# Six spread buffers instead of five in the first layer of a two-layer graph network, and its additions moved by one or two tiles

## The chip, the cores and the metric

The kernel runs on one core of a Trainium2 chip. The metric is the device time of one execution in microseconds. Five engines work beside each other: TensorE (PE, with its weight loads shown apart as PEld), VectorE (DVE), ScalarE (ACT), GpSimd (POOL) and SyncE (SP). They meet only through semaphores that the program increments and waits for.

## The reference

A graph has 12500 nodes with 32 features each and 212500 edges (`src`, `dst`), sorted by `dst`. Two layers follow each other, each with a residual and a layer norm:

```
deg = segment_sum(1, dst);  dinv = where(deg > 0, rsqrt(deg), 0)
x = layernorm(x + segment_sum(x[src] * dinv[src] * dinv[dst], dst))      # first layer
h = relu(edge_attr_32 @ W1 + b1);  w = h @ W2 + b2                        # per edge
m = messages(x[src], edge_attr_4, w)                                      # tensor products, 32 wide
x = layernorm(x + segment_sum(m, dst) + x @ si)                           # second layer
```

The change touches the first layer alone, which sums rows of x, scaled by `dinv`, over the edges that end in each node.

## The kernel before

The edges lie in 1664 tiles of 128 edges. Two ways of summing share them in the first layer:

- 49 *chunks* of 16 tiles are gathered. POOL issues sixteen indirect DMAs for a chunk (L515) into one of two buffers, DVE makes the chunk's one-hots (`one_hots`, L1099), PE multiplies rows by one-hots (`window_sums`, L708), and DVE adds the two result windows to `sumT_all` (`add_gathered`, L1254), at places that it loads into registers first (`load_bases`, L1106).
- The other 880 tiles are counted, in 80 *units* of 11 tiles. For tile i DVE writes two one-hot matrices (`spread_tile`): a small one, `ohlow`, from the low seven bits of the source index (L1209, 128 columns), and a wide one, `spread`, from its high part and the node's place (L1211, 1092 columns). PE multiplies the two into a ring of two PSUM slots of three banks each (`count_tile`, L751, three matmuls per tile), ACT copies the counts to SBUF (L556), except for tile 5 of each unit, which DVE copies (L1218). When a unit is full, PE multiplies its counts by a table of all nodes' scaled rows (`apply_counts`, L766, 98 matmuls, done in ten shares during the next unit's tiles). ACT takes the result (`take_rows`, L565), PE moves it to its place (`place_unit`, L775), with a one-hot that DVE makes (`place_of`, L1238), and DVE adds it (`add_unit`, L1246).

The order on each engine is written out by hand: a loop over units u ("turns") and tiles t, and at given t the other work. On PE: after tile 1 the placing of unit u-2, after tile 4 the rows of a finished group of nodes (`sums_to_rows`, L739), after tile 7 the window sums of a chunk, if one is due in this turn, and after each tile from 1 on a share of the previous unit's `apply_counts`. On DVE: the spread of tile t first, then what the change moves. Seven groups of nodes are normalised in the course of the layer (`fetch_rows`, `centre`, `scale`; six of them during it).

DVE runs ahead of PE by the number of spread buffers, `KR`: `spread_tile(i)` waits until tile i-KR has been counted (`s_count`). PE's `count_tile(i)` waits for spread i (`s_spread`) and, since PSUM has two slots, for the copy of tile i-2 (`s_evict` of ACT or `s_evict_d` of DVE):

```
if i >= KR:
    dve.wait_ge(s_count, i - KR + 1)
...
pe.wait_ge(s_spread, i + 1)
if i >= 2:
    ...
        pe.wait_ge(s_evict, act_evicts(i - 1))
```

The five spread buffers lie in `prod_all`, which the second layer uses for products. The small one-hots lie in the tensor `lane`, in a ring of sixteen.

Of the kernel before, what the change touches and what calls it, by code (L numbers as in the profile page):

```python
# [7 lines left out]
BF16 = mybir.dt.bfloat16  # L8
# [7 lines left out]
P = 128  # L16
TPG = 4
GPC = 4
TPC = TPG * GPC
# [10 lines left out]
RANGES = 3  # L30
HR = 33
HB = 14
KR = 5
GB = 14
SLACK = 40
WIDE = 512
# [13 lines left out]
def gnn_program(nc, x_d, src_d, dst_d, first_d, efT_d, sh_d, w1_d, b1_d, w2_d, si_d, out_d):  # L50
# [10 lines left out]
    NC = P  # L61
# [9 lines left out]
    RW = HR * TWIN  # L71
    LW = -(-RANGES * RW // 4) * 4
# [40 lines left out]
    groups_at = {turn_of(g): g for g in range(NG)}  # L113
# [9 lines left out]
    with ctx:  # L123
# [41 lines left out]
        lane = sb("lane", [P, NC, TPC], BF16)  # L165
# [48 lines left out]
        near_lanes = sb("near_lanes", [P, LW], F16)  # L214
# [3 lines left out]
        low = sb("low", [P, DT])  # L218
# [8 lines left out]
        flat = prod_all[:].rearrange("p b t c i o -> p (b t c i o)")  # L227
        flat1 = prod_all[:, 1].rearrange("p t c i o -> p (t c i o)")
        dsrc = flat[:, 0:DT].bitcast(I32)
        spread = [flat[:, b * LW // 2:(b + 1) * LW // 2].bitcast(BF16) for b in range(KR)]  # L230
        ohlow = lane[:].rearrange("p c t -> p (c t)").rearrange("p (t l) -> p t l", l=P)
        counts = [t[:].bitcast(BF16).rearrange("p (h w) -> p h w", w=P) for t in room]
        node_at = z_row[0:U].rearrange("p g f -> p (g f)")[:, P:2 * P]
        tile_at_i = z_row[0:U].rearrange("p g f -> p (g f)")[:, 2 * P:2 * P + UT].bitcast(I32)
# [23 lines left out]
        ps_ring = [ps[:, RANGES * b:RANGES * (b + 1), 0:RW] for b in range(2)]  # L258
# [387 lines left out]
        def _(pe):  # L646
# [9 lines left out]
            with pe.If(all_near == 1):  # L656

                for n in range(CHUNKS):
                    if n % 4 == 0:
                        pe.wait_ge(s_toh, n // 4 + 1)  # L660
                    mm = pe.matmul(ps_count, ones_at[:, CHUNKS - n:2 * CHUNKS - n],
                                   oht[:, n // 4 % 4, TPC * (n % 4):TPC * (n % 4 + 1), :].rearrange("p t w -> p (t w)"),
                                   start=(n == 0), stop=(n == CHUNKS - 1))
                    if n % 4 == 3:
                        mm.then_inc(s_tmm, 1)
                for i in range(TWIN):
                    a, b = ((ohhi_v, ohlo_v), (ohhi_w, ohlo_w))[i % 2]
# [75 lines left out]
            def count_tile(i):  # L743
                pe.wait_ge(s_spread, i + 1)
                if i >= 2:
                    if (i - 2) % UT in DVE_TILES:
                        pe.wait_ge(s_evict_d, dve_evicts(i - 1))
                    else:
                        pe.wait_ge(s_evict, act_evicts(i - 1))
                for r in range(RANGES):  # L750
                    mm = pe.matmul(ps_ring[i % 2][:, r, :], ohlow[:, i % TPC, :], spread[i % KR][:, r * RW:(r + 1) * RW],  # L751
                                   start=True, stop=True)
                mm.then_inc(s_count, 1)

# [151 lines left out]
        def _(dve):  # L906
# [299 lines left out]
            def spread_tile(i):  # L1206
                if i >= KR:
                    dve.wait_ge(s_count, i - KR + 1)
                dve.tensor_scalar(ohlow[:, i % TPC, :], near_lanes[:, 0:P], low[:, i:i + 1], None,  # L1209
                                  ALU.is_equal).then_inc(s_ohlow, 1)  # L1210
                dve.tensor_scalar(spread[i % KR], near_lanes[:], key[:, i:i + 1], None, ALU.is_equal).then_inc(s_spread, 1)  # L1211

# [76 lines left out]
            with dve.If(all_near == 1):  # L1289
                for u in range(U + 2):  # L1290
                    for t in range(UT):
                        if u < U:
                            spread_tile(u * UT + t)
                        made = u * UT + t - (KR - 1)
                        if 0 <= made < DT and made % UT in DVE_TILES:
                            evict(made // UT, made % UT)
                        if u == 0 and t == 3:
                            clear_pads(0)
                            rest_of_high_part()
                        if u == 0 and t == 4:  # L1300
                            one_hots(0, 0)
                            one_hots(0, 1)
                        if u == 0 and t == 6:
                            low_part()
                            dve.wait_ge(s_low_part, 1)
                            clear_pads(1)
                            dve.wait_ge(s_zero, 1)
                        if t == 1 and u >= 1:
                            for n in chunks_of(u - 1):
                                add_gathered(n, load_bases(chunk_tile(n)))  # L1310
                        if t == 4 and u >= 1:
                            for n in chunks_of(u - 1):
                                if n + 2 < CG:
                                    one_hots(0, n + 2)
                        if t == 6 and u >= 2:
                            add_unit(u - 2)
                        if t == 6 and u - 1 in groups_at:
                            scale(0, groups_at[u - 1], z_row[:], groups_at[u - 1] + 1)
                        if t == 8 and 1 <= u <= U:
                            place_of(u - 1)  # L1320
                        if t == 9 and u in groups_at:
                            g = groups_at[u]
                            fetch_rows(0, g, z_row[:])
                            centre(0, g, z_row[:]).then_inc(s_last[0] if g == NG - 1 else s_var[0], 1)
                scale(0, NG - 1, z_row[:], NG)
# [187 lines left out]
```

## Time and profile before

| what | value |
|---|---|
| median of 3 runs | 5208.59 us (5207.59 to 5217.97) |
| the profiled execution's own time | 5221.92 us |
| its span, first to last instruction | 5220.1 us |
| PE, PEld busy in the span | 2910.2 us, 2132.4 us |
| DVE busy | 2792.1 us |
| ACT busy | 1393.7 us |
| POOL busy | 2380.6 us |
| TensorE's mean granted clock | 0.746 of full |

The span is that of one execution; its own time includes the little that lies around it. Busy times of engines overlap, and an idle engine costs nothing where another sets the pace. PE's recorded ends are modelled. A wait for several semaphores is put down to the one that came last by the profile; "remote" marks a wait whose semaphore rose at a time that is far from the recorded end of the instruction that raises it.

### The profile page before, as it was taken

The numbers are of one execution on the slowest core, as the hardware profiler recorded it, in microseconds if no ns is written. First come the engines' busy times: TensorE is split into PE (matmuls) and PEld (weight loads), VectorE is DVE, ScalarE is ACT, GpSimd is POOL, SyncE is SP. The second block draws the span as 40 slices with busy tenths as digits, with TensorE's granted clock in tenths as the row PEclk, the third lists the DMA queues.
The fourth block names the chain that finished last, engine by engine and source line by source line (L and its number), as shares of the span: only waits on it lengthen the run. The fifth ranks groups of instructions, "written<-read, shape, count | busy, mean of one in ns | idle before, by whom it ended". The sixth has DMA issues, their size and how long they took to land.

```text
span 5220.1 us, 54068 instructions
## 1 busy us (share of the span) xinstructions
PE 2910.2 (56%) x20030; PEld 2132.4 (41%) x20030; DVE 2792.1 (53%) x4357; ACT 1393.7 (27%) x1643; POOL 2380.6 (46%) x2473
## 2 busy tenths in 40 slices
PE   5466666666565664555455545545554545555555
PEld 3344444444454453333334333333333333333334
DVE  8344444444444442656566656655665655656566
ACT  2355445545454552111111111111111111111111
POOL 2534443444434334445445544554444544455443
PEclk9778787787777786767777767767776776767677
DMA  2000000000000010100010000100010000101011
GB/s 47 10 7 9 9 9 8 8 8 8 8 7 9 7 22 13 20 18 20 17 20 19 19 18 18 21 19 18 18 20 17 19 19 18 20 18 21 16 20 26
DMA packets 187966, 84.72 MB, mean 16 GB/s; under 512 B 131337, under 2 KB 174153, under 8 KB 187721
## 3 DMA queue, kind: packets, MB, share of 16 engines
q0 software_dynamic: 78336, 40.26, 5.3%
q1 hardware_dynamic: 109385, 41.08, 3.5%
q8 instruction: 168, 2.75, 0.2%
q14 instruction: 77, 0.63, 0.0%
HBM read 76.34 MB, written 4.81 MB: 16 GB/s over the span
## 4 chain that ended last, share of the span: by engine, by line
PE 30%; DVE 27%; issue 23%; another core or an unknown queue 14%; ACT 4%; DVEq 1%; DMA 0%; SPq 0%; ACTq 0%
DVE stage L1395 10%; PE ps L751 10%; PE ps L708 6%; PE ps L865 6%; DVE prod_all L1385 5%; PE ps L766 5%; ACT room L556 4%; DVE prod_all L1379 3%; DVE oh L1099 2%; PE ps L739 1%; DVE prod_all L1211 1%; PE ps L857 1%; DVE stage L1404 1%; DVE sumT_all L1118 1%
## 5 line engine op out<-in xcount | busy, mean ns | idle before, releaser
L515 POOL DMA_INDIRECT xg<-x_table,idx x1664 | 1569.8, 943 | 1675.8 <-DVE stage L1369 1084.5
L515 POOL DMA_INDIRECT xg<-scaled_x_table,idx x784 | 803.1, 1024 | 1089.6 <-issue 627.0
L865 PE MATMUL ps<-w2t,hT 128*128 128x256 f32 x3328 | 1011.0, 447 | 516.8 <-issue 330.5
L556 ACT ACTIVATE room<-ps 128x1089 bf16<-128x1089 f32 x800 | 908.8, 1189 | 913.4 <-remote 520.2
L865 PEld LDWEIGHTS ps<-w2t,hT 128*128 128x128 f32 x3328 | 730.7, 224 | 893.6 <-issue 680.5
L1379 DVE TENSOR_TENSOR prod_all<-ps,stage 128x768 f32<-128x768 f32 x416 | 397.9, 957 | 1284.3 <-remote 790.3
L751 PE MATMUL ps<-prod_all,lane 128*128 128x363 bf16 x2640 | 648.4, 361 | 619.7 <-ACT room L556 258.1
L708 PE MATMUL ps<-oh,stage 128*64 128x76 f32 x3328 | 400.6, 280 | 952.5 <-issue 686.2
L611 ACT ACTIVATE hT<-ps,b 64x512 f32<-64x512 f32 x416 | 284.1, 683 | 1816.0 <-PE ps L857 737.5
L708 PEld LDWEIGHTS ps<-oh,stage 128*64 128x64 f32 x3328 | 343.8, 179 | 979.1 <-issue 678.6
L1395 DVE TENSOR_REDUCE stage<-prod_all 128x192 f32<-128x1536 f32 x416 | 723.9, 1742 | 0.0
L1209 DVE TENSOR_SCALAR lane<-near_lanes,low 128x128 bf16<-128x128 f16 x880 | 225.4, 256 | 850.8 <-remote 519.3
L766 PE MATMUL ps<-stage,room 128*128 128x96 bf16 x7840 | 540.6, 222 | 25.4 <-issue 25.3
L766 PEld LDWEIGHTS ps<-stage,room 128*128 128x128 bf16 x7840 | 486.2, 108 | 142.5 <-issue 70.2
L751 PEld LDWEIGHTS ps<-prod_all,lane 128*128 128x128 bf16 x2640 | 222.8, 105 | 781.0 <-DVE prod_all L1211 492.3
L1211 DVE TENSOR_SCALAR prod_all<-near_lanes,key 128x1092 bf16<-128x1092 f16 x880 | 452.6, 514 | 0.0
L1385 DVE TENSOR_TENSOR prod_all<-ps,stage 128x768 f32<-128x768 f32 x416 | 394.3, 948 | 0.0
L857 PE MATMUL ps<-efT,w 128*128 128x512 f32 x416 | 266.2, 723 | 27.0 <-issue 25.6
L628 ACT ACTIVATE ps<-sh 128x64 f32<-128x64 f32 x104 | 23.7, 228 | 898.8 <-DMA sh<-in_sh 796.7
L1099 DVE TENSOR_TENSOR oh<-rel_b,ps 128x1216 f32<-128x1216 bf16 x104 | 147.1, 1414 | 44.9 <-ACT ps L628 44.9
L1218 DVE CAST room<-ps 128x1089 bf16<-128x1089 f32 x80 | 103.3, 1292 | 80.9 <-PE ps L751 59.8
L708 PE MATMUL ps<-oh,xg 128*32 128x76 f32 x1568 | 131.4, 247 | 16.1 <-issue 16.1
(144 smaller groups left out, 1336.7 us busy)
## 6 DMA issues: line engine op xcount, KB each, us to landing
efT<-in_efT SPq DMA_DIRECT2D x104, 256.0 KB
xg<-x_table,idx POOLq DMA_INDIRECT x1664
xg<-scaled_x_table,idx POOLq DMA_INDIRECT x784
sh<-in_sh SPq DMA_DIRECT2D x104, 32.0 KB
idx<-in_src SPq DMA_DIRECT2D x104, 8.0 KB
idx<-in_src SPq DMA_DIRECT2D x98, 4.0 KB
scaled_x_table<-room SPq DMA_DIRECT2D x2, 784.0 KB, 7.6
x_table<-x_sb SPq DMA_DIRECT2D x7, 224.0 KB, 4.3
```

Of the source, the lines that this page charges most:

```text
L515: pool.indirect_dma_start(rows[k][:, t, :], None, table, bass.IndirectOffsetOnAxis(ap=idx[k][:, t:t + 1], axis=0),).then_inc(s_g[layer][k] ...
L556: act.activation(counts[u % 2][:, :, t * TWIN:(t + 1) * TWIN].rearrange("p (r h) w -> p r h w", r=RANGES), ps_ring[i % 2].rearrange("p r ( ...
L611: act.activation(hT[b][0:HID, :], ps_h[b], ACT.Relu, bias=b1[b * HID:(b + 1) * HID, :]).then_inc(s_relu, 1)
L708: mm = pe.matmul(ps_sum[layer][:, t // TPS, :], rows[:, t, :], oh[layer][k][:, t, :], start=(t % TPS == 0), stop=(t % TPS == TPS - 1))
L751: mm = pe.matmul(ps_ring[i % 2][:, r, :], ohlow[:, i % TPC, :], spread[i % KR][:, r * RW:(r + 1) * RW], start=True, stop=True)
L766: mm = pe.matmul(ps_dense, counts[u % 2][:, h, :], table[:, h, :], start=(h == 0), stop=(h == NP - 1))
L857: pe.matmul(ps_h2, w1[:, j:j + 2, :].rearrange("p g h -> p (g h)"), efT[k][:], start=True, stop=True).then_inc(s_h, 2)
L865: mm = pe.matmul(ps_w[j % 2][:, t, :], hT[j % 2][:, t * P:(t + 1) * P], w2t[:].rearrange("p c o i -> p (c o i)"), start=True, stop=True)
L1211: dve.tensor_scalar(spread[i % KR], near_lanes[:], key[:, i:i + 1], None, ALU.is_equal).then_inc(s_spread, 1)
L1379: dve.tensor_tensor(prod[b][:, :, 0:3], ps_w[b][:, :, 0:3 * MUL * MUL].rearrange("p t (c o i) -> p t c o i", c=3, o=MUL), feat[k][:, cut]. ...
L1385: dve.tensor_tensor(prod[b][:, :, 3:6], ps_w[b][:, :, 3 * MUL * MUL:].rearrange("p t (o i) -> p t o i", o=MUL).unsqueeze(2) .to_broadcast( ...
L1395: dve.tensor_reduce(msg[k][:, TPG * j:TPG * (j + 1), 0:6 * MUL], prod[j % 2].rearrange("p t c o i -> p t (c o) i"), AX_X, ALU.add).then_in ...
```

## The change

A sixth spread buffer is added. There is no room for it in `prod_all`, so it is placed in `lane`, whose ring of small one-hots shrinks from sixteen to seven. DVE's other work of the first layer, which is ordered by t, is moved: the addition of a gathered chunk from t = 1 to 3, the next one-hots of a chunk from 4 to 5, the addition of a unit from 6 to 7, the fetching of a finished group from 9 to 10. The scaling of a group (t = 6) and the making of a place (t = 8) stay.

```diff
-KR = 5
+KR = 6
+LR = 7
...
-        spread = [flat[:, b * LW // 2:(b + 1) * LW // 2].bitcast(BF16) for b in range(KR)]
-        ohlow = lane[:].rearrange("p c t -> p (c t)").rearrange("p (t l) -> p t l", l=P)
+        lane_flat = lane[:].rearrange("p c t -> p (c t)")
+        ohlow = lane_flat[:, 0:LR * P].rearrange("p (t l) -> p t l", l=P)
+        spread = [flat[:, b * LW // 2:(b + 1) * LW // 2].bitcast(BF16) for b in range(KR - 1)]
+        spread.append(lane_flat[:, LR * P:LR * P + LW])
...
-                    mm = pe.matmul(ps_ring[i % 2][:, r, :], ohlow[:, i % TPC, :], spread[i % KR][:, r * RW:(r + 1) * RW],
+                    mm = pe.matmul(ps_ring[i % 2][:, r, :], ohlow[:, i % LR, :], spread[i % KR][:, r * RW:(r + 1) * RW],
...
-                dve.tensor_scalar(ohlow[:, i % TPC, :], near_lanes[:, 0:P], low[:, i:i + 1], None,
+                dve.tensor_scalar(ohlow[:, i % LR, :], near_lanes[:, 0:P], low[:, i:i + 1], None,
...
-                        if t == 1 and u >= 1:
+                        if t == 3 and u >= 1:
                             for n in chunks_of(u - 1):
                                 add_gathered(n, load_bases(chunk_tile(n)))
-                        if t == 4 and u >= 1:
+                        if t == 5 and u >= 1:
                             for n in chunks_of(u - 1):
                                 if n + 2 < CG:
                                     one_hots(0, n + 2)
-                        if t == 6 and u >= 2:
+                        if t == 7 and u >= 2:
                             add_unit(u - 2)
                         if t == 6 and u - 1 in groups_at:
                             scale(0, groups_at[u - 1], z_row[:], groups_at[u - 1] + 1)
                         if t == 8 and 1 <= u <= U:
                             place_of(u - 1)
-                        if t == 9 and u in groups_at:
+                        if t == 10 and u in groups_at:
                             g = groups_at[u]
                             fetch_rows(0, g, z_row[:])
```

## Rows read from the trace of the kernel before

**Rows 1.** Groups of instructions by line, 102 to 1956 us (first layer's tiles).

```profile
L556 ACT ACTIVATE room<-ps 128x1089 bf16<-128x1089 f32 x800 | 908.8, 1189 | 913.4 <-remote 520.2 <-PE ps L751 368.1 <-issue 24.2
...
L751 PE MATMUL ps<-prod_all,lane 128*128 128x363 bf16 x2640 | 648.4, 361 | 619.7 <-ACT room L556 258.1 <-DVE prod_all L1211 229.2 <-issue 96.7
...
L1211 DVE TENSOR_SCALAR prod_all<-near_lanes,key 128x1092 bf16<-128x1092 f16 x880 | 452.6, 514 | 0.0
L1209 DVE TENSOR_SCALAR lane<-near_lanes,low 128x128 bf16<-128x128 f16 x879 | 225.2, 256 | 850.8 <-remote 519.3 <-PE ps L751 303.2 <-issue 25.3
...
L1099 DVE TENSOR_TENSOR oh<-rel_b,near_lanes 128x1216 f32<-128x1216 bf16 x49 | 69.4, 1419 | 0.0
...
L775 PE MATMUL ps<-place_u,rows_u 128*96 128x104 f32 x156 | 28.8, 267 | 6.7 <-ACT rows_u L565 6.6
...
L1238 DVE TENSOR_SCALAR place_u<-lane_f,pos 128x104 f32<-128x104 f32 x79 | 22.6, 285 | 0.0
L1254 DVE TENSOR_TENSOR sumT_all<-sumT_all,ps 32x76 f32 x96 | 21.3, 222 | 86.7 <-PE ps L708 79.8 <-issue 0.5
...
L1246 DVE TENSOR_TENSOR sumT_all<-sumT_all,ps 96x104 f32 x78 | 19.4, 248 | 0.9 <-remote 0.9
...
L570 ACT ACTIVATE std<-var,eps 128x14 f32<-128x14 f32 x6 | 1.8, 304 | 0.0
L1181 DVE RECIPROCAL root<-std 128x14 f32<-128x14 f32 x6 | 1.4, 228 | 0.0
```

**Rows 2.** Busy time in four stretches: layer, before, after and during one gather.

```profile
core 0: us, PE busy (x) PEld busy (x) DVE busy (x) ACT busy (x) POOL busy (x), PEclk, DMA share, GB/s
102.00:1956.00 1854.00, 1166.78 (x12242) 854.50 (x12242) 828.21 (x2193) 921.42 (x885) 803.07 (x784) 0.79 0.07 10
...
1013.00:1034.80 21.80, 16.88 (x193) 12.69 (x194) 12.90 (x36) 14.39 (x14) 0.00 (x0) 0.82 0.02 2
992.00:1013.00 21.00, 9.21 (x108) 6.66 (x106) 6.64 (x18) 8.50 (x8) 16.08 (x16) 0.86 0.09 13
```

**Rows 3.** Timeline inside that gather: start, duration, idle before, releaser.

```profile
1005.49 1.17 ACT L556 ACTIVATE room<-ps 128x1089 bf16<-128x1089 f32 x1 [2.88 <-remote]
1005.66 0.51 DVE L1211 TENSOR_SCALAR prod_all<-near_lanes,key 128x1092 bf16<-128x1092 f16 x1
1006.81 0.69 PE L751 MATMUL ps<-prod_all,lane 128*128 128x363 bf16 x3 [3.00 <-DVE prod_all L1211]
1015.47 1.18 ACT L556 ACTIVATE room<-ps 128x1089 bf16<-128x1089 f32 x1 [8.80 <-remote]
1015.47 0.25 DVE L1209 TENSOR_SCALAR lane<-near_lanes,low 128x128 bf16<-128x128 f16 x1 [9.12 <-remote]
```

**Rows 4.** Spreads (L1211) begun by a moment: stretch, length, busy (count).

```profile
100.00:1006.80 906.80, 220.54 (x427) 0.79 0.07 9
100.00:1028.13 928.13, 226.03 (x438) 0.78 0.07 9
100.00:1281.57 1181.57, 283.64 (x550) 0.78 0.06 9
```

**Rows 5.** Count matmuls (L751, three a tile) begun by the same moments.

```profile
100.00:1006.80 906.80, 314.47 (x1269) 0.79 0.07 9
100.00:1028.13 928.13, 322.13 (x1299) 0.78 0.07 9
100.00:1281.57 1181.57, 406.56 (x1647) 0.78 0.06 9
```

**Rows 6.** Timeline, the three starts that found a spread only just made.

```profile
1280.33 0.62 DVE L1176 TENSOR_REDUCE var<-z_sq 128x14 f32<-128x448 f32 x1
...
1281.58 0.64 PE L751 MATMUL ps<-prod_all,lane 128*128 128x363 bf16 x3 [1.02 <-DVE prod_all L1211]
1553.81 0.64 PE L751 MATMUL ps<-prod_all,lane 128*128 128x363 bf16 x3 [0.75 <-ACT room L556]
1856.94 0.48 PE L751 MATMUL ps<-prod_all,lane 128*128 128x363 bf16 x2 [0.43 <-DVE prod_all L1211]
```

**Rows 7.** One line each: durations (min/median/max ns) of L1106, L1211 and L751.

```profile
L1106 DVEq TENSOR_LOAD <-first_i x153: 339/343/972, 163.6 to 5201.7; - x153
L1211 DVE TENSOR_SCALAR prod_all<-near_lanes,key x880: 484/499/700, 101.8 to 1952.1; 128x1092 bf16<-128x1092 f16 x176
L751 PE MATMUL ps<-prod_all,lane x2640: 314/318/513, 102.4 to 1955.3; 128*128 128x363 bf16 x189
```

**Rows 8.** Timeline of DVE behind a window sum.

```profile
1105.71 0.25 DVE L1209 TENSOR_SCALAR lane<-near_lanes,low 128x128 bf16<-128x128 f16 x1
1105.87 0.50 DVE L1211 TENSOR_SCALAR prod_all<-near_lanes,key 128x1092 bf16<-128x1092 f16 x1
1107.78 0.58 DVE L1254 TENSOR_TENSOR sumT_all<-sumT_all,ps 32x76 f32 x2 [1.41 <-PE ps L708]
1108.68 0.26 DVE L1209 TENSOR_SCALAR lane<-near_lanes,low 128x128 bf16<-128x128 f16 x1 [0.33 <-PE ps L751]
```

More of the change, by code:

```diff
@@ L229, in gnn_program @@
         dsrc = flat[:, 0:DT].bitcast(I32)
-        spread = [flat[:, b * LW // 2:(b + 1) * LW // 2].bitcast(BF16) for b in range(KR)]
-        ohlow = lane[:].rearrange("p c t -> p (c t)").rearrange("p (t l) -> p t l", l=P)
+        lane_flat = lane[:].rearrange("p c t -> p (c t)")
+        ohlow = lane_flat[:, 0:LR * P].rearrange("p (t l) -> p t l", l=P)
+        spread = [flat[:, b * LW // 2:(b + 1) * LW // 2].bitcast(BF16) for b in range(KR - 1)]
+        spread.append(lane_flat[:, LR * P:LR * P + LW])
+        assert LR * P + LW <= NC * TPC and LR > KR
         counts = [t[:].bitcast(BF16).rearrange("p (h w) -> p h w", w=P) for t in room]
```

## The prediction

> **What bounds the kernel now.** I read the groups of instructions of the first layer first, since the change touches nothing else; then the busy time of stretches inside it; then the timeline of one gather; and last a count of how far DVE is ahead of PE at single moments, because the first view points to the wrong engine.
>
> The tiles of the first layer take from 102 to 1956 us, 1854 us for 880 tiles, 2.1 us a tile [rows 2]. No engine fills that: PE is busy for 1167 us of it, ACT for 921, DVE for 828, POOL for 803 [rows 2]. So it is a matter of waits. Three lines form a ring: PE counts a tile (L751), ACT copies it out of one of two PSUM slots (L556), and PE may then count the tile after next. DVE's spreads (L1209, L1211) feed this ring from the side. In the groups, PE idles 619.7 us before L751; 258.1 us of it are put down to ACT's copy and 229.2 us to DVE's spread L1211 [rows 1]. ACT and DVE in turn idle 913.4 and 850.8 us, and 520.2 and 519.3 us of these are "remote", that is, the counting semaphore rose long after the recorded end of the matmul that raises it [rows 1].
>
> The stretches say when. While the sixteen indirect DMAs of one chunk are issued (992 to 1013 us) PE is busy for 9.2 of 21.0 us; in the 21.8 us after it, without a gather, for 16.9 us [rows 2]. Within the gather ACT and DVE stand idle and start in the same instant, at 1015.47, after 8.80 and 9.12 us of waiting for the same semaphore of PE [rows 3]. Whether the matmul ended late or its signal came late the rows do not say. The Trainium skill ("Perfetto Trace Analysis", "Tensor Engine Instruction") states that TensorE's end in a profile is an estimate, which fits a recorded end too early by microseconds, and changes no number here.
>
> Now the 229.2 us that the profile puts down to DVE. The gather's timeline has such a case: PE starts a tile at 1006.81 after 3.00 us, "DVE L1211" [rows 3]. By 1006.80 DVE had begun 427 spreads, the last of them at 1005.66 and done by 1006.17 [rows 3, 4]; PE had begun 1269 / 3 = 423 tiles [rows 5]. So PE was about to start tile 423 (counting from 0), and spreads 423 to 426 lay ready: it didn't wait for DVE. What had just ended is ACT's copy, 1005.49 + 1.17 = 1006.66, 0.15 us before the start [rows 3]. At 1028.13, a moment without a gather, it is 438 spreads against 1299 / 3 = 433 tiles: five ready [rows 4, 5]. Both engines run off the same semaphore of PE, so a spread often ends just as PE starts, and the profile takes it for the cause; it is the spread of a tile four or five later. Counting this way at all 880 starts, I find four or five spreads ready at 779 of them, three or two at 84, one at 17. A PE that truly waits for DVE must find its one spread just ended. Apart from the very first tile, that is so three times, with 1.02, 0.75 and 0.43 us of idle PE [rows 6]. The first of the three shows the picture: 550 spreads against 1647 / 3 = 549 tiles [rows 4, 5]. All three stand at the last tile of a turn in which a group of nodes is normalised: DVE does its six wide instructions of some 0.62 us each, the last of them shown, and cannot make spreads meanwhile [rows 6].
>
> So the ring of PE and ACT through two PSUM slots, with late signals during the gathers, sets the first layer's pace. DVE is four tiles ahead of it nearly everywhere.
>
> **The change part by part.**
>
> *Sixth buffer.* It lets DVE be five tiles ahead instead of four. What it can give back is PE's time at the starts where no spread was ready in time: 1.02 + 0.75 + 0.43 = 2.20 us [rows 6]. One tile more of lead is about 1 us of counting in a stretch without gather (a tile's three matmuls at a median of 318 ns [rows 7]), as much as the largest of the three waits, so I take all 2.2 us away. The low bound is 0, since ACT may be what PE waits for next. Everywhere else PE waits for a copy, and no copy starts earlier: ACT's wait for the count is untouched. DVE's own copy (tile 5, L1218) keeps its place too. Before, it stands behind spread i+4, which waits for tile i-1; after, behind spread i+5, which with six buffers waits for tile i-1 as well.
>
> *Moved steps.* With one more buffer a step at the same t would run one tile earlier against PE. So the next one-hots (4 to 5), the addition of a unit (6 to 7) and the fetching of a group (9 to 10) stand where they stood against PE: cost nothing. The place (t = 8) and the scaling (t = 6) run one tile earlier. The place waits for L775, which stands behind PE's tile 1; it ran behind tile 3 and now behind tile 2, and had no idle time before it: 0.0 us for 79 [rows 1]. The scaling waits for ACT's square root, 304 ns, and DVE had no idle time before its reciprocal, x6 with 0.0 [rows 1]; at worst it now waits about a tile, 1 us, six times, with the next spread queued behind it and five lying ready: nothing on the path, 6 us if there were no lead.
>
> *The gathered addition* (1 to 3) moves one tile later against PE. Before, DVE arrived at it as PE began the window sums and stood there: 79.8 us in all [rows 1], 1.41 us in the case shown, from the end of the spread at 1106.37 to 1107.78 [rows 8]. Now it arrives one tile after the window sums and finds them done. The 79.8 us are no gain: DVE had spreads ready and will stand the same time before the next L1209, where it already idles 850.8 us [rows 1]. What was hidden in that wait now shows on DVE: the register load, 0.34 to 0.97 us [rows 7], beside 0.58 us for the two additions [rows 8]. That is at most 1.55 us for each of 49 chunks, 76 us, behind which the next spread is queued; five spreads lie ready, so I take 0. Who waits for the addition: PE's placing step after tile 1 of the next turn, four tiles after tile 8. PE idles 6.7 us there now, 6.6 of it for ACT [rows 1], and four tiles are longer than 1.55 us. No DMA is moved past another: the gathers wait for PE's window sums, and SP's index loads for the gathers.
>
> *Buffer in `lane`.* No row has a spread written to `lane`, or matmuls that take both operands from it. For a sixth of the tiles, 147, PE would read both there. The upper bound is the slowest L751, 513 instead of 361 ns: 147 x 3 x 0.152 = 67 us. The lower is 0. L1211's 484 to 700 ns over five places in one tensor and L751's median of 318 ns near its minimum of 314 [rows 7] show no place that is slower than another, so I take 0. DVE's side, 700 instead of 499 ns for 147 tiles, is 30 us, hidden by its 850.8 us of idle time. The ring of seven adds no wait: slot i is rewritten by spread i+7, which waits for tile i+1.
>
> Sum: 5220.1 - 2.2 = 5217.9 us for the span, or 5221.9 - 2.2 = 5219.7 for the execution's own time. That execution lies 13.3 us above the median; the median less 2.2 is 5206.4 us.
>
> One rule speaks for more. The Trainium skill ("Perfetto Trace Analysis", "Optimization Strategy") says that the same gap repeated on the engine that should be full can mean too few buffers. Here it would make the gap before L751 a sign of too few spread buffers, and is the first rival. By the trace it is rather the two PSUM slots that run short, and these stay two.
>
> **The rivals.**
>
> *The spread buffers do bind, in the gathers' restarts.* For it: the 229.2 us put down to L1211 [rows 1], and that after each stall DVE makes a spread, about 0.66 us (L1209 begins at 1105.71, L1211 ends at 1106.37 [rows 8]), before it comes to anything else. If each of 49 gathers restarted one spread earlier, that is 49 x 0.66 = 32 us: 5176 us. If all 229.2 us went, 4979 us. Against it: the counts, four ready at such a start [rows 4, 5].
>
> *The moved addition costs the lead.* Between t = 3 and t = 7 DVE now has the addition (up to 1.55 us), the one-hots (1.42 us [rows 1]), a unit's addition and four spreads close together. If the lead were gone there, PE would lose up to 49 x 1.55 = 76 us: 5285 us; with the median load of 0.34 us it is 49 x 0.92 = 45 us, 5254 us. It decides only from the point where PE finds no spread ready. Against it: DVE needs 4 x 0.66 + 1.55 + 1.42 + 0.25 = 5.9 us (a unit's addition is 0.25 us [rows 1]) for a stretch in which PE counts four tiles in some 4 us, so it loses two tiles out of five at most, and regains them before t = 3 comes again. Reads from `lane` (up to 67 us) end on the same side and are counted with it.
>
> **How the numbers follow.** A measurement of this kernel can tell about 0.2%, 10.4 us, from no change. I give 0.84 to the forecast (0 to -2.2 us, same), 0.10 to the first rival in whatever part that exceeds 10 us, 0.06 to the losses. The predicted time is 5206 us. The runs of before scatter by 10 us, and the gathers' stalls can fall a little differently, so the forecast alone covers 5197 to 5215; taking in part of each rival the range is 5192 to 5218 us.
>
> **What would show it.** In the profile after: first layer's tiles again some 1850 us; DVE five or six spreads ahead at most starts; idle before L1254 near zero and idle before L1209 larger by about as much; ACT's and DVE's "remote" near 520 us each; PE's idle time before L751 near 620 us, though its split between ACT and DVE may shift, as both end close together; the three waits at the groups gone; L751's mean near 361 ns. The prediction is wrong if the time before L751 falls by more than 10 us, which would mean that DVE's place in the ring mattered, or if starts with one spread or none become common after the moved addition.

## The result and the profile after

The changed kernel takes 5276.2 us (median, 5261.9 to 5286.0), the kernel before, on the same chip, 5213.2 us. The ratio is 1.0118 with a 95% interval of 1.0101 to 1.0134: slower by 1.2%, where no change was forecast and 5192 to 5218 us allowed. The profiled execution took 5277.5 us.

All of the loss lies in the first layer. From the first count matmul to the last it took 1853.2 us and now takes 1915.6 us, 62.4 us more, or 1.27 us for each of its 49 gathers. The groups of that stretch, in the kernel after (columns as in [rows 1]):

```profile
L560 ACT ACTIVATE room<-ps 128x1089 bf16<-128x1089 f32 x800 | 903.2, 1191 | 980.8 <-remote 593.7 <-PE ps L755 356.8 <-issue 29.5
L519 POOL DMA_INDIRECT xg<-scaled_x_table,idx x784 | 781.1, 996 | 1171.5 <-issue 675.9 <-PE ps L712 417.1 <-DMA scaled_x_table<-room 78.5
...
L755 PE MATMUL ps<-prod_all,lane 128*128 128x363 bf16 x2202 | 557.8, 370 | 520.0 <-DVE prod_all L1215 203.1 <-ACT room L560 197.6 <-issue 55.6
...
L1215 DVE TENSOR_SCALAR prod_all<-near_lanes,key 128x1092 bf16<-128x1092 f16 x733 | 371.2, 506 | 0.0
L1213 DVE TENSOR_SCALAR lane<-near_lanes,low 128x128 bf16<-128x128 f16 x879 | 227.7, 259 | 959.0 <-remote 584.8 <-PE ps L755 338.9 <-issue 30.1
...
L755 PE MATMUL ps<-lane 128*128 128x363 bf16 x438 | 112.0, 372 | 106.8 <-DVE prod_all L1215 55.4 <-ACT room L560 32.1 <-issue 18.6
...
L1215 DVE TENSOR_SCALAR lane<-near_lanes,key 128x1092 bf16<-128x1092 f16 x146 | 74.1, 508 | 0.0
...
L1258 DVE TENSOR_TENSOR sumT_all<-sumT_all,ps 32x76 f32 x96 | 21.3, 222 | 19.4 <-issue 12.7 <-DVE sumT_all L1258 0.5
```

Lines stand four further down than before. Set beside [rows 1], what the change was to do is there: the gathered addition (now L1258) hardly waits any more, 19.4 instead of 86.7 us, and counts from a spread in `lane` take 372 ns where those from `prod_all` take 370. But the "remote" time, in which a count's signal is late, went up by 73.5 us before ACT's copy and by 65.5 us before DVE's L1213: that is the loss. And POOL's line went the other way: 781.1 us for the same 784 indirect DMAs, which were 803.07 us in [rows 2]. GpSimd got faster and the layer slower. The busy time of the layer says the same of PE:

```profile
102.00:2020.00 1918.00, 1201.60 (x12253) 875.42 (x12254) 816.30 (x2193) 916.92 (x886) 781.07 (x784) 0.76 0.06 9
```

Against [rows 2], PE is busy for 35 us more with the same matmuls, at a mean granted clock of 0.76 instead of 0.79 (a mean over its two levels, 1.2 and 2.4 GHz), and idle for 29 us more.

The order of things at the start of a gather shows what happened. First the kernel before, the gather that begins at 1451.00 (start, duration, idle time before and its releaser):

```profile
1450.35 0.58 DVE L1254 TENSOR_TENSOR sumT_all<-sumT_all,ps 32x76 f32 x2 [1.41 <-PE ps L708]
...
1451.00 1.04 POOL L515 DMA_INDIRECT xg<-scaled_x_table,idx  x1 [18.60 <-PE ps L708]
...
1454.44 1.42 DVE L1099 TENSOR_TENSOR oh<-rel_b,near_lanes 128x1216 f32<-128x1216 bf16 x1
1454.96 1.72 POOL L515 DMA_INDIRECT xg<-scaled_x_table,idx  x1 [0.30 <-issue]
...
1456.98 0.95 POOL L515 DMA_INDIRECT xg<-scaled_x_table,idx  x1 [0.30 <-issue]
...
1464.23 1.17 ACT L556 ACTIVATE room<-ps 128x1089 bf16<-128x1089 f32 x1 [2.88 <-remote]
...
1473.53 1.18 ACT L556 ACTIVATE room<-ps 128x1089 bf16<-128x1089 f32 x1 [8.13 <-remote]
```

Then the kernel after, the gather that begins at 1495.59:

```profile
1495.59 1.03 POOL L519 DMA_INDIRECT xg<-scaled_x_table,idx  x1 [18.39 <-PE ps L712]
...
1496.44 0.22 DVE L1258 TENSOR_TENSOR sumT_all<-sumT_all,ps 32x76 f32 x1
...
1497.14 0.22 DVE L1258 TENSOR_TENSOR sumT_all<-sumT_all,ps 32x76 f32 x1 [0.48 <-DVE sumT_all L1258]
...
1499.62 1.04 POOL L519 DMA_INDIRECT xg<-scaled_x_table,idx  x1 [0.30 <-issue]
1499.77 1.42 DVE L1103 TENSOR_TENSOR oh<-rel_b,near_lanes 128x1216 f32<-128x1216 bf16 x1
...
1500.97 1.04 POOL L519 DMA_INDIRECT xg<-scaled_x_table,idx  x1 [0.30 <-issue]
...
1512.17 1.49 ACT L560 ACTIVATE room<-ps 128x1089 bf16<-128x1089 f32 x1 [7.46 <-remote]
...
1517.09 0.10 PEld L770 LDWEIGHTS ps<-stage,room 128*128 128x128 bf16 x1 [0.61 <-issue]
1517.79 0.10 PEld L770 LDWEIGHTS ps<-stage,room 128*128 128x128 bf16 x1 [0.59 <-issue]
...
1518.58 2.21 ACT L560 ACTIVATE room<-ps 128x1089 bf16<-128x1089 f32 x2 [4.93 <-remote]
```

Before, the addition was done ahead of the gather, since DVE stood waiting for the window sums; the one-hots came 3.44 us after the gather's first DMA, and the fourth DMA, which began while they ran, took 1.72 us instead of 0.94. After, the addition lies inside the gather, the one-hots come 4.18 us after the first DMA, 0.15 us behind the start of a DMA, and that one and the next take 1.04 us each. The one-hots thus hold GpSimd up by 0.2 us instead of 0.8. Its DMAs follow each other every 1.25 us from then on, and it is while they do that PE's counts come late.

This is no accident of two gathers. The table below has medians over the 47 gathers behind the first two, worked out from the traces: when the one-hots start after the gather's first DMA, which of the sixteen DMAs take long (a median of 1.10 us or more, where one alone takes 0.94), and how long the gather takes from its first DMA to the end of its last; then the mean number of counts signalled in the first 23.5 us after the gather's start, and the layer from the first count matmul to the last. A gather is 0.68 us shorter than before, and 1.1 fewer tiles are counted.

### The profile page after: what moved, and what is told of

The parts are those of the page before. It is cut to its first block, busy times and chain, and to the rows that moved or that the text cites. A ratio compares the mean times of both kernels' runs of the same rounds, so it can differ in the third digit from the quotient of the medians.

```text
span 5275.7 us, 54068 instructions
## 1 busy us (share of the span) xinstructions
PE 2948.1 (56%) x20030; PEld 2155.1 (41%) x20030; DVE 2780.2 (53%) x4357; ACT 1387.8 (26%) x1643; POOL 2357.3 (45%) x2473
## 4 chain that ended last, share of the span: by engine, by line
PE 29%; DVE 28%; issue 21%; another core or an unknown queue 18%; ACT 3%; DVEq 1%; DMA 1%; SPq 0%; ACTq 0%
DVE stage L1399 10%; PE ps L755 9%; PE ps L869 6%; PE ps L712 6%; DVE prod_all L1389 5%; PE ps L770 5%; DVE prod_all L1383 3%; ACT room L560 2%; DVE prod_all L1215 2%; DVE oh L1103 2%; PE ps L743 1%; DVE lane L1213 1%; PE ps L861 1%; DVE stage L1408 1%
## 5 line engine op out<-in xcount | busy, mean ns | idle before, releaser
L519 POOL DMA_INDIRECT xg<-scaled_x_table,idx x784 | 781.1, 996 | 1171.5 <-issue 675.9
L755 PE MATMUL ps<-prod_all,lane 128*128 128x363 bf16 x2202 | 557.8, 370 | 520.0 <-DVE prod_all L1215 203.1
L1213 DVE TENSOR_SCALAR lane<-near_lanes,low 128x128 bf16<-128x128 f16 x880 | 228.0, 259 | 959.0 <-remote 584.8
L770 PE MATMUL ps<-stage,room 128*128 128x96 bf16 x7840 | 566.2, 225 | 64.6 <-issue 64.3
L770 PEld LDWEIGHTS ps<-stage,room 128*128 128x128 bf16 x7840 | 504.5, 110 | 189.4 <-issue 120.3
L755 PEld LDWEIGHTS ps<-prod_all,lane 128*128 128x128 bf16 x2202 | 190.0, 107 | 659.7 <-DVE prod_all L1215 342.7
L1215 DVE TENSOR_SCALAR prod_all<-near_lanes,key 128x1092 bf16<-128x1092 f16 x734 | 371.7, 506 | 0.0
L861 PE MATMUL ps<-efT,w 128*128 128x512 f32 x416 | 265.1, 720 | 22.8 <-issue 22.0
L755 PE MATMUL ps<-lane 128*128 128x363 bf16 x438 | 112.0, 372 | 106.8 <-DVE prod_all L1215 55.4
```

The source lines that it names most:

```text
L519: pool.indirect_dma_start(rows[k][:, t, :], None, table, bass.IndirectOffsetOnAxis(ap=idx[k][:, t:t + 1], axis=0),).then_inc(s_g[layer][k] ...
L755: mm = pe.matmul(ps_ring[i % 2][:, r, :], ohlow[:, i % LR, :], spread[i % KR][:, r * RW:(r + 1) * RW], start=True, stop=True)
L770: mm = pe.matmul(ps_dense, counts[u % 2][:, h, :], table[:, h, :], start=(h == 0), stop=(h == NP - 1))
L861: pe.matmul(ps_h2, w1[:, j:j + 2, :].rearrange("p g h -> p (g h)"), efT[k][:], start=True, stop=True).then_inc(s_h, 2)
```

## The experiments

Each ratio is to runs of the kernel before on the same chip. Three chips were used, e1 to e4, e5 to e8 and e9 to e12, and the kernel before takes 5120, 5127 and 5211 us on them, so times are compared within a group only. Times that the expectations of e1 to e4 name are those of the first chip (5213 us before, 5276 us after) and are read here as ratios. "Theory A" in them is that the place of DVE's steps in a gather decides, "Theory B" that the sixth buffer itself costs.

```
kernel                      one-hots  long DMAs (us)        gather  counts  layer
before                      +3.45     4th 1.73              20.89   9.2     1853.2
after                       +4.18     4th 1.15              20.21   8.1     1915.6
e1 six buffers, old steps   +1.73     1st 1.39              20.23   8.7     1894.1
e2 five buffers, moved      +6.42     4th 1.12, 6th 2.10    21.26   9.6     1755.2
e3 fifth buffer in lane     +3.39     4th 1.73              20.93   9.9     1799.2
e4 after, addition at 2     +3.38     4th 1.73              20.93   9.9     1803.5
e5 after, again             +4.08     4th 1.12              20.16   8.3     1893.9
e6 one-hots elsewhere       17 of 47  none                  20.03   8.0     1915.1
e7 one-hots three times     several   4th 1.13, 7th 1.38    22.78   9.6     1753.0
e8 before, paced            +3.36     4th 1.72              23.99   12.0    1542.2
e9 after, paced             +4.15     4th 1.10, 12th 1.20   23.84   11.9    1563.3
e10 before, pairs           +3.46     4th 1.73, 11th 1.17   20.97   9.4     1845.6
e12 before, unrolled        +3.45     4th 1.73, 11th 1.18   20.97   9.4     1841.6
```

**e1, six buffers only.** The changed kernel with its steps put back to the old t.

```diff
-                        if t == 3 and u >= 1:
+                        if t == 1 and u >= 1:
-                        if t == 5 and u >= 1:
+                        if t == 4 and u >= 1:
-                        if t == 7 and u >= 2:
+                        if t == 6 and u >= 2:
-                        if t == 10 and u in groups_at:
+                        if t == 9 and u in groups_at:
```

> Six buffers, all steps at their old t (1, 4, 6, 9). Theory A (place of DVE's steps in the gather): the addition is again done before a gather's DMAs begin and the one-hots come a tile earlier than before, so DVE holds GpSimd's first DMAs up at least as long as before (a gather of 20.7 us or more, 7 or more tiles counted in it): 5195 to 5225 us, as before the change. Theory B (the sixth buffer itself costs, by its place in lane or by the deeper lead): 5260 to 5290 us, as after the change.

**e2, the moved steps only.** The kernel before, five buffers, with the steps at 3, 5, 7 and 10.

```diff
-                        if t == 1 and u >= 1:
+                        if t == 3 and u >= 1:
-                        if t == 4 and u >= 1:
+                        if t == 5 and u >= 1:
-                        if t == 6 and u >= 2:
+                        if t == 7 and u >= 2:
-                        if t == 9 and u in groups_at:
+                        if t == 10 and u in groups_at:
```

> Five buffers as before, the four steps at t = 3, 5, 7, 10. Theory A: the addition falls into the gather and the one-hots come still later, so the gathers run undisturbed (20.2 us, 6 tiles): 5255 to 5295 us. Theory B: nothing of the cost is here, 5200 to 5225 us.

**e3, a buffer in `lane`.** The changed kernel's places, with five buffers (four in `prod_all`, one in `lane`) and the four steps put back as in e1.

```diff
-KR = 6
+KR = 5
```

> Five buffers, the fifth of them in lane with a ring of seven small one-hots, old steps. If reading both operands from lane costs, a fifth of the tiles (176) pays what 147 paid: 62 x 176 / 147 = 74 us, 5287 us. Theory A, and theory B by the deeper lead: 5200 to 5225 us.

**e4, the addition one tile earlier.** The changed kernel with one number changed.

```diff
-                        if t == 3 and u >= 1:
+                        if t == 2 and u >= 1:
                             for n in chunks_of(u - 1):
                                 add_gathered(n, load_bases(chunk_tile(n)))
```

> The changed kernel with the addition of a gathered chunk at t = 2 instead of 3, so that against PE it stands where it stood before the change. Theory A: the addition is done before the gather begins, one-hots as before: 5195 to 5225 us. Theory B: 5260 to 5290 us.

The four ratios are 1.0172 [1.0153, 1.0191], 0.9936 [0.9916, 0.9957], 0.9997 [0.9982, 1.0012] and 1.0005 [0.9990, 1.0020]. e3 and e4 settle the parts: five buffers with one of them in `lane` cost nothing, and all of the change with the addition at t = 2 costs nothing. So one tile of the addition's place makes the loss. But e1 and e2 came out otherwise than Theory A had it: early steps with six buffers lost 1.7%, and late steps with five buffers won 0.6%. e1 is what Theory B gave, but e4, with six buffers and no loss, rules that out. "The addition later costs" is therefore not the rule. Theory A had put e1's gathers at 20.7 us or more and e2's at 20.2 us, and they took 20.23 and 21.26 us: it had the place of the one-hots among the DMAs wrong. The gather's timeline in e1 and in e2 shows it:

```profile
941.47 0.94 POOL L519 DMA_INDIRECT xg<-scaled_x_table,idx  x1 [0.30 <-issue]
941.50 1.43 DVE L1103 TENSOR_TENSOR oh<-rel_b,near_lanes 128x1216 f32<-128x1216 bf16 x1
942.72 1.02 POOL L519 DMA_INDIRECT xg<-scaled_x_table,idx  x1 [0.30 <-issue]
```

```profile
956.03 1.41 DVE L1099 TENSOR_TENSOR oh<-rel_b,near_lanes 128x1216 f32<-128x1216 bf16 x1
956.15 2.10 POOL L515 DMA_INDIRECT xg<-scaled_x_table,idx  x1 [0.30 <-issue]
```

A DMA that begins while the one-hots run ends 0.81 us after them: 943.74 to 942.93 in e1, 958.25 to 957.44 in e2, 1456.68 to 1455.86 before, 1502.01 to 1501.19 after (0.82 in the last two). One that began ahead of them is held up little: 0.94 us in e1, 1.04 us in the case shown of the kernel after, where the fourth DMA has a median of 1.15 us. So what the one-hots take from GpSimd, between nothing and some 1.2 us, depends on where in the 1.25 us between two DMAs they start. In e1 they start just behind a DMA's start, in e2 just ahead of one. The addition's place and the number of spreads in hand shift that; whether that gains or loses does not follow from "earlier" or "later" against PE. The Trainium skill ("SBUF — State Buffer", "Who interferes with whom") states that a DVE instruction with two SBUF inputs contends with a GpSimd instruction that reads SBUF. The same section of the Trainium skill infers that a `tensor_tensor` does not stall the generation of a DMA's descriptors (the entries that say what it moves). The one-hots are a `tensor_tensor` with two SBUF inputs, and the DMAs that began behind their start took 1.72 and 2.10 us, so here the measurement decides: they do hold the DMA's instruction up. It shows on one side alone: one-hots that began 0.03 us behind a DMA's start took 1.43 us (e1), others 1.41 and 1.42. Which access the DMA's instruction waits for is not shown.

In the table the four go by the length of the gather, not by the place of the steps: against e3 and e4 (20.93 us, a layer of 1801 us) e1's gather is 0.70 us shorter and costs 93/49 = 1.9 us each, e2's is 0.33 us longer and saves 46/49 = 0.9 us each. So the theory for the next four runs is that drawing GpSimd's DMAs out is a gain, though GpSimd itself gets slower.

**e5, the changed kernel again**, unaltered, beside the next three.

> The changed kernel once more, so that it stands beside the others on one chip. Every theory: 1.0 to 1.4% over before. Theory A names the cause: a gather's DMAs take 20.2 us, held up by DVE's one-hots for about 0.3 us in all, against 0.8 us before.

**e6, one-hots outside the early gather.** The kernel before, its next one-hots at t = 3 of a turn later.

```diff
-                        if t == 4 and u >= 1:
-                            for n in chunks_of(u - 1):
+                        if t == 3 and u >= 2:
+                            for n in chunks_of(u - 2):
                                 if n + 2 < CG:
                                     one_hots(0, n + 2)
```

> The kernel before, but a chunk's next one-hots made one turn later, at t = 3, when the gather is over or nearly so. Theory A (the one-hots help because they hold GpSimd's DMAs up for 0.8 us early in a gather): the gathers take 20.0 to 20.4 us, fewer tiles are counted in them, 1 to 2% slower than before. Theory C (any DVE work inside a gather costs): same or up to 1% faster.

**e7, one-hots written three times.** The changed kernel; two more, useless writes of the same one-hots at t = 5 and 6, 94 in all, signalled on a semaphore of their own, and the real one at t = 8.

```diff
-                        if t == 5 and u >= 1:
+                        if t in (5, 6, 8) and u >= 1:
                             for n in chunks_of(u - 1):
                                 if n + 2 < CG:
-                                    one_hots(0, n + 2)
+                                    one_hots(0, n + 2, t == 8)
```

> The changed kernel, with every chunk's one-hots written three times, at t = 5, 6 and 8, the last one signalled: 98 writes of 1.42 us more, 139 us of DVE time that computes nothing new. Theory A: each write that overlaps the start of a DMA holds it up by 0 to 1.3 us, and each us of hold shortens a chunk's period by 2 to 3.5 us, so 50 to 250 us faster than the changed kernel: from even with before to 4% faster. Theory C: more DVE work, so even with the changed kernel or slower, 1 to 3% over before.

**e8, paced gathers.** The kernel before, with the first layer's gathers written out, and each DMA behind a gather's first held until one more tile has been counted.

```diff
                 for t in range(TPC):
+                    if paced is not None and t:
+                        pool.wait_ge(s_count, paced + t)
                     pool.indirect_dma_start(
...
+                if layer == 0:
+                    for n in range(2, CG):
+                        gather(0, n % 2, n // 2, rows, source, chunk_turn(n - 2) * UT + 7)
+                    continue
```

> The kernel before, but GpSimd waits before each of a chunk's DMAs until one more tile has been counted (the first two excepted), so the sixteen spread over some 15 tiles instead of running back to back. If PE is slowed by DMAs that follow each other without a gap, the counts go on at about 1 us a tile plus little: 5 to 12% faster than before. If every DMA costs PE its 0.9 us wherever it falls: within 1% of before.

The ratios: e5 1.0178 [1.0142, 1.0215], the loss again, somewhat larger on this chip; e6 1.0219 [1.0183, 1.0254], with the shortest gathers; e7 0.9880 [0.9833, 0.9927]: 94 x 1.41 = 133 us of added work for DVE make the changed kernel 2.9% faster (5073.1 against 5222.3 us), with gathers drawn out to 22.8 us; e8 0.9490 [0.9457, 0.9523], 260 us less than before. All four came out on the side that the theory had them, but not in every size: the losses of e5 and e6 lie above their spans (1.4% and 2%), e8 at the near edge of its 5 to 12%, and e7 gains some 1.1 us of the layer for each us that a gather is drawn out, where 2 to 3.5 were expected. Nor does length alone set the layer: e7's gathers of 22.78 us and e2's of 21.26 give the same 1753 and 1755 us, on chips on which the kernel before takes 5127 and 5120 us.

e6 holds a test within one run. Its one-hots still fall into 17 of the 47 gathers, in which 8.6 counts are signalled; in the other 30, without them, 7.6. In the kernel before, the same two sets of gathers have 9.2 each. In e7 the held DMAs differ from gather to gather, so the medians hide them: in 17 gathers the 6th takes 2.1 us and the 7th some 2.4. The "remote" time follows, on one chip (e5, 102 to 1998 us, and e7, 102 to 1857 us):

```profile
L560 ACT ACTIVATE room<-ps 128x1089 bf16<-128x1089 f32 x800 | 903.6, 1191 | 974.5 <-remote 623.8 <-PE ps L755 341.9 <-issue 8.2
```

```profile
L561 ACT ACTIVATE room<-ps 128x1089 bf16<-128x1089 f32 x800 | 910.3, 1187 | 779.5 <-remote 414.1 <-PE ps L756 344.4 <-issue 19.6
```

In the groups of e8's layer (102 to 1645 us) the "remote" time is less than half of that in [rows 1], where it was 520.2 us before ACT's copy and 519.3 us before DVE's L1209 (on another chip):

```profile
L560 ACT ACTIVATE room<-ps 128x1089 bf16<-128x1089 f32 x799 | 906.1, 1186 | 601.4 <-PE ps L755 337.8 <-remote 245.5 <-issue 17.3
...
L755 PE MATMUL ps<-prod_all,lane 128*128 128x363 bf16 x2640 | 620.7, 348 | 427.1 <-ACT room L560 251.9 <-DVE prod_all L1215 85.2 <-issue 68.0
L1213 DVE TENSOR_SCALAR lane<-near_lanes,low 128x128 bf16<-128x128 f16 x880 | 227.6, 259 | 548.7 <-PE ps L755 311.9 <-remote 218.5 <-issue 17.1
```

One gather of e8 shows the pace at work (timeline, POOL and ACT). Up to 914.54 the DMAs came back to back, and ACT's copy waits 5.80 us for its signal; GpSimd then waits as well, 1.38 and 1.25 us, and ACT's next copies start after 0.70 us of idle time.

```profile
914.54 0.94 POOL L517 DMA_INDIRECT xg<-scaled_x_table,idx  x1 [0.30 <-issue]
916.62 1.49 ACT L560 ACTIVATE room<-ps 128x1089 bf16<-128x1089 f32 x1 [5.80 <-remote]
916.86 0.94 POOL L517 DMA_INDIRECT xg<-scaled_x_table,idx  x1 [1.38 <-remote]
918.81 2.22 ACT L560 ACTIVATE room<-ps 128x1089 bf16<-128x1089 f32 x2 [0.70 <-remote]
919.05 0.94 POOL L517 DMA_INDIRECT xg<-scaled_x_table,idx  x1 [1.25 <-remote]
```

**e9, the change, paced.** The changed kernel with e8's edit.

> The changed kernel, with each of a gather's indirect DMAs behind the first held until one more tile has been counted. Theory (the change costs only because its one-hots no longer hold a DMA up while the DMAs come back to back): with the DMAs spaced it costs nothing, so the ratio to the kernel before is that of the kernel before when paced, 0.949, within 0.5%, and the first layer takes some 1542 us. Rival (the moved steps or the sixth buffer cost in themselves): 1.2 to 1.8% above that, 0.960 to 0.966.

**e10, in pairs.** The kernel before with e8's loop, two DMAs for each tile counted.

```diff
-                    if paced is not None and t:
-                        pool.wait_ge(s_count, paced + t)
+                    if paced is not None and t > 1 and t % 2 == 0:
+                        pool.wait_ge(s_count, paced + t // 2)
```

> The kernel before, with a gather's DMAs held in pairs: two of them for each tile counted. Theory (how close the DMAs follow each other sets PE's pace): two DMAs of 0.94 us in the time of one tile, 1.75 us at the best pace, are still nearly back to back; eight tiles instead of seven or eight are counted while a gather runs, so 0.98 to 1.00 of the kernel before. Rival (any wait of GpSimd between DMAs is enough): 0.95 to 0.96.

**e11, one DMA a gather.** The kernel before, with fifteen of the sixteen indirect DMAs of each later gather of the first layer left out, and the waits for them set to the one that is left.

```diff
-                for t in range(TPC):
+                for t in range(TPC if paced is None else 1):
```

> The kernel before with one indirect DMA instead of sixteen in each of the first layer's 49 gathers behind the first two chunks: fifteen of sixteen gathered tiles are left out. Theory (the gathers cost what lies between the pace inside and outside them): 10.4 tiles in the 16.8 us between two gathers are 1.6 us a tile, so 880 tiles in some 1420 us instead of 1853, with room of 60 us for what is left: a ratio of 0.91 to 0.925. Rival (the late signals come from PE's ring itself): a layer above 1700 us, a ratio over 0.97.

**e12, the loop written out.** The kernel before with e8's unrolled loop and no pacing.

```diff
+                if layer == 0:
+                    for n in range(2, CG):
+                        gather(0, n % 2, n // 2, rows, source)
+                    continue
```

> The kernel before with the first layer's gathers of GpSimd written out instead of looped over, no wait added: what the paced kernels share besides the pacing. Theory: within 0.3% of the kernel before, first layer's time the same within 10 us. Rival (part of the paced kernel's 5% comes from the loop that went): 0.95 to 0.99.

The ratios: e9 0.9440 [0.9412, 0.9468], e10 0.9988 [0.9975, 1.0001], e11 0.8587 [0.8561, 0.8613], e12 0.9991 [0.9977, 1.0004]. With the DMAs paced the change costs nothing (e9, 0.5% below e8's ratio where the rival had it 1.2 to 1.8% above): what it lost was lost by way of GpSimd. The two ratios are from different chips, and e9's layer took 1563 us where 1542, e8's on a faster chip, was expected; the 0.5% is therefore not read as a gain. The written-out loop gives nothing (e12), so e8's 5% is the pacing. Two DMAs for each tile counted are as close as no pacing: e10's gathers take 20.97 us like those of e12. e11 went well beyond what was expected, 0.91 to 0.925. Its layer, 102 to 1222 us, by the busy time of engines and two groups:

```profile
102.00:1222.00 1120.00, 988.36 (x12242) 751.43 (x12242) 804.28 (x2193) 883.44 (x885) 87.60 (x79) 0.98 0.04 5
```

```profile
L558 ACT ACTIVATE room<-ps 128x1089 bf16<-128x1089 f32 x800 | 880.9, 1205 | 234.5 <-PE ps L753 202.3 <-remote 28.0 <-issue 3.9
L753 PE MATMUL ps<-prod_all,lane 128*128 128x363 bf16 x2640 | 563.7, 322 | 137.1 <-DVE prod_all L1213 82.5 <-ACT room L558 47.3 <-DVE room L1220 3.9
```

The layer takes 1119.0 us from first to last count, that of e12 on the same chip 1841.6. The "remote" time is 28.0 us, all but gone. The expectation took the pace between gathers, 1.6 us a tile, for the undisturbed one; undisturbed it is 1119/880 = 1.27 us, with a granted clock of 0.98 (2.4 GHz nearly throughout) where the kernel before has 0.79 [rows 2], and with 322 ns for a count matmul where it has 361 [rows 1]. PE, which here hardly idles, comes to 88% busy. The stalls thus cost twice: as idle time, and behind them as matmuls at the lower clock, between the gathers too (0.82 in the stretch of [rows 2] behind a gather).

## Why the prediction was wrong

*The bound* was right in its main point and not followed to its end. The ring of PE and ACT with late signals in the gathers does set the layer, and spreads do not. DVE is now five or six spreads ahead at 759 of the 880 starts (counted as for [rows 4, 5]). But the prediction took the late signals as given, "the rows do not say", and so nothing in it could change their number.

*The sixth buffer, 0 to -2.2 us:* held in itself. Of the three waits [rows 6], 0.16 us are left. It has its share in the loss only by the phase: e1, six buffers with the old steps, lost 1.7%; e4, six buffers with the addition at 2, nothing.

*The next one-hots "stand where they stood against PE: cost nothing", and the gathered addition, "I take 0":* here it failed. The step asked who on PE waits for DVE, found five spreads in hand, and stopped. It looked at the gathers in one sentence, "No DMA is moved past another", which is true of the order and not of the time: against the gather's DMAs the addition went from 0.64 us ahead of the first to 1.47 us behind it (medians), and the one-hots from 3.45 to 4.18 us, out of the place where they held the fourth DMA up by 0.79 us. It is the addition that moved them there, as e4 shows. The term was put at 0 and measured 62 us. The 79.8 us wait of [rows 1] was no gain, as predicted, but it had had an effect: it kept the addition out of the gather.

*`lane`, 0 of at most 67 us:* right, by e3 (0.9997) and by the 372 against 370 ns. The ring of seven added no wait.

*The rivals.* The first did not occur. The second has the sign and, with 5254 to 5285 us, even the time, but not the mechanism: it needed starts with no spread ready, and starts with one or two in hand are 23 of 880, against 27 before. A time that fits is not a cause shown.

*What would show it:* the idle time of L1254 fell as forecast, that before the count matmuls stayed near 620 us (520.0 + 106.8), and the lead grew. "Remote near 520 us each" and "first layer some 1850 us" were the two that failed, and they point at the gathers. Neither sign that it gave of being wrong appeared: the time before the count matmuls did not fall (626.8 against 619.7 us), and starts with one or two spreads did not become common.

*What stays open.* Why PE's counts come late while indirect DMAs follow each other every 1.25 us isn't shown. PE then begins single weight loads 0.7 us apart (1517.09 and 1517.79 above) though nothing that the profile shows is waited for. A wait for instructions to be loaded does not account for these stalls: in 10 of the changed kernel's 47 gathers no block comes on q8 or q14, the queues that bring instructions, from 1 us ahead of the gather to 23.5 us behind its start, and these have 7.9 counts against 8.2 in the others. In the gather shown, from 1496 to 1520 us, a single one of 8 KB comes on q14, at 1497.85, ahead of the stall. The queues of that stretch (packets, MB, share of 16 engines):

```profile
q0 software_dynamic: 512, 0.26, 7.2%
q1 hardware_dynamic: 288, 0.01, 0.6%
q14 instruction: 1, 0.01, 0.1%
```

Whether it is GpSimd's work for a DMA or the transfer that delays PE wasn't tried.

## What to carry to other kernels

Before an edit that moves an instruction is put down at nothing, look at it against every engine that it shares something with, not only against the engine that waits for its result: here DVE's one-hots met GpSimd's DMAs, and a shift of 0.7 us decided. A "remote" wait that returns with each gather is a cost to be attacked and no background: e11 puts all that hangs on it at 723 of 1842 us, and one wait per DMA (e8, e9) gets 5% back. When a faster engine makes the kernel slower, try to slow it down on purpose before explaining it.

## What the runs showed of the hardware

An indirect DMA of GpSimd that begins while DVE compares two SBUF tensors (128x1216, 1.42 us) ends some 0.81 us after that instruction (0.81 to 0.83 us in 46 of 48 cases of the kernel before), so 0.94 us become up to 2.10. Indirect DMAs back to back leave 8 to 10 counts in 23.5 us, paced ones 12. The granted clock was lower behind a stall: the three count matmuls of a tile take 0.63 us in full run (1497.07, in the changed kernel) and 1.07 us behind 6.39 us in which PE idled (1513.80), at granted clocks of 1.00 and 0.50, which are 2.4 and 1.2 GHz. The busy time of these two stretches (columns as in [rows 2]):

```profile
1497.07:1497.70 0.63, 0.63 (x9) 0.46 (x8) 0.56 (x3) 0.63 (x1) 0.63 (x1) 1.00 0.18 26
1513.80:1514.87 1.07, 1.07 (x6) 0.61 (x7) 0.00 (x0) 0.00 (x0) 0.77 (x2) 0.50 0.10 15
```

The kernel before runs at 5120 to 5213 us on different chips, and the same change costs 1.2% on one and 1.8% on another.
